# A graph attention kernel, layer 0: the sum that one block hands to the next is rescaled on ScalarE, in eight copies, instead of on VectorE

## The chip, the cores and the metric

The kernel runs on one core of one Trainium2 chip. The metric is the device time of one execution, in microseconds (us). Engines are called PE (TensorE matmul), DVE (VectorE), ACT (ScalarE), POOL (GpSimd) and SP (SyncE), as in the profile.

## What is computed

Two graph layers run over 12,500 nodes with 256 features and 200,000 edges, which are sorted by destination node. Both begin with a layer norm and a ReLU, and their output is added to x. Cut to what matters here, layer 0 is:

```python
Q = (h @ Wq).reshape(n, H, HD); K = ...; V = ...          # H = 8 heads, HD = 32
score = einsum('ehd,ehd->eh', K[src], Q[dst]) / sqrt(HD) + edge_bias
m = segment_max(score, dst)
ex = exp(score - m[dst])
denom = segment_sum(ex, dst)
out = segment_sum((ex / denom[dst])[:, :, None] * V[src], dst)
out = out.reshape(n, DIM) @ Wp + bp                        # then two layer norms around an FFN
```

Layer 1 is a graph attention of the same form, with scores `leaky_relu(el[src] + er[dst])` of one number per head, so it needs no product of rows of 256. In both layers a node's edges may lie on both sides of a border between two pieces of the work, so partial sums are carried across.

## The kernel before

**Stages.** The trace shows five stages: the tables of K, V and Q (to about 375 us), the edges of layer 0 (375 to 2660), a dense stage per tile of nodes with the output projection, the FFN and the tables of layer 1 (to 3660), the edges of layer 1 (to 5780), and a final stage. The change is in the edges of layer 0.

**Blocks and steps.** Edges are taken in spans of 256 (two chunks of 128). A step is one span against one tile of 128 nodes; a block is 8 steps (`ST`); there are 880 steps and 110 blocks (`NB`) per layer. POOL gathers the rows of a span from `kv_tab` by indirect DMA, SP loads the tile's Q rows and hands over the landed spans.

**What a block does in layer 0.** For each step PE spreads Q rows over the edges (`spread`, writes `bank<-qs,oht`), DVE multiplies them with the K rows (`product`, tile `prod`) and sums per head (`reduce`, tile `sred`). After 8 steps `scores` writes `S`; then a chain that passes between PE, DVE and ACT finds the running maximum of each node over the block (PE turns `S`; DVE `chunk_scans`; PE turns three columns; ACT copies the row to `wlf`; DVE `row_scans` writes `U`, `Y`, `ct`; ACT `entering`, PE `columns`, DVE `whole_scans`, DVE `below_maximum`), and ACT `weights` takes the exponential, `ex`. ACT `rescale` and `factors` make `rm`, one factor per node and head: by how much the sum of the last block shrinks since the maximum has grown. DVE `weigh` multiplies the V rows with `ex` (tile `ev`), PE `agg` sums them by node with a one-hot matrix (`bank<-ev,oh`) and DVE `add` (L1299) writes `acc` = the step before's sum, if it is of the same tile, plus the bank. ACT also makes the one-hot matrices (`distances` writes `absd`, `onehots` writes `oh`, `turned` copies their transposes to `oht`) and stores `acc` by DMA.

**Carried sums.** The first `add` of a block takes its previous sum from `accr` (128x264: 8 heads of 32 values and one denominator). `accr` is the last `acc` of the block before, times `rm`. DVE's `rescaled` (L1276) makes it in one instruction, and signals `resc`.

**Order.** Nothing is scheduled by a tool. Each engine's function `edge_phase` writes its own stream, in order: `turn(B)` runs over `s` = 0 to 7 and, for each `s`, works on block B's products, on A = B - 1 (its chain, its first weights and sums) and on B - 2 (its last weights and sums). The engines meet by semaphores alone. At `s` = 6 DVE does the product of step 6 of B, `rescaled(A)`, the weights of step 2 of A, the sum of products, and the add of step 0 of A. On ACT at `s` = 6 come `links(B)` (tile `ats`, waits for PE's transpose of `arep`), `first_node(B+1)` (two activations on 128x1), `turned`, four `distances`, and a store of sums; at `s` = 7 come the `onehots`.

Of the kernel before, what the change touches and what calls it, by code (L numbers as in the profile page):

```python
# [23 lines left out]
ACT = mybir.ActivationFunctionType  # L24
# [3 lines left out]
N, D, H, E = 12500, 256, 8, 200000  # L28
HD = D // H
# [6 lines left out]
ST = 8  # L36
CH = 2 * ST
RW = CH + 1
NB = -(-(NSPAN + NT) // ST)
# [55 lines left out]
def step_at(B, s):  # L95

    return B.on(s // ST), s % ST
# [38 lines left out]
def build(nc, x, last, edges, span_src, Wq, Wk, Wv, Wp, bp, g1, b1n, g2, b2n, W1, b1, W2, b2,  # L136
          Wl, bl, Wg, al, ar, gb, out):
    ctx = ExitStack()
    with ctx:
        def sb(name, shape, dt=F32):  # L140
            return ctx.enter_context(nc.sbuf_tensor(name, shape, dt))
# [53 lines left out]
        acc = sb("acc", [P, 2, ST, HV])  # L195
        accr = sb("accr", [P, HV])
# [15 lines left out]
        rm = sb("rm", [P, 2, H])  # L212
# [76 lines left out]
        E_ = {}  # L289
# [290 lines left out]
        def _(act):  # L580
            def copy(o, i_, s):
                act.activation(o, i_, ACT.Copy).then_inc(s, 1)  # L582
# [65 lines left out]
            def factors(B):  # L648

                act.wait_ge(E_["r_mm"], B.c + 1)  # L650
                act.wait_ge(E_["oh0_made"], 2 * B.c + 2)
                act.activation(rm[:, B.par, :], bank[7][:, 392:392 + H], ACT.Identity, scale=oh0[:, B.par, 0:1],  # L652
                               bias=oh0[:, B.par, 1:2]).then_inc(E_["rm_made"], 1)

            def carried(B):

                copy(wlf[0:1, 1, 0:H * RW].rearrange("p (h c) -> p h c", c=RW)[:, :, 0],
                     U[0:1, 0:H * RW].rearrange("p (h c) -> p h c", c=RW)[:, :, CH], E_["carried"])
# [7 lines left out]
            def row_values(B):  # L666
                act.wait_ge(E_["rows_mm"], B.c + 1)
                copy(wlf[0:1, :, 1:].rearrange("p q (h c) -> p q h c", c=RW)[:, :, :, 0:CH],
                     bank[7][0:1, 0:3 * P].rearrange("p (q h c) -> p q h c", q=3, c=CH), E_["rows_cp"])
# [9 lines left out]
            def rescale(B):  # L679

                act.wait_ge(E_["row"], ROW * B.c + 3)
                act.activation(rx[:, :], ct[:, :], ACT.Relu).then_inc(E_["rx_made"], 1)
                act.wait_ge(E_["rx_made"], B.c + 1)
                act.activation(rexp[:, :], rx[:, :], ACT.Exp, scale=-1.0).then_inc(E_["r_exp"], 1)

            def weights(B):
                act.wait_ge(E_["dmade"], B.c + 1)
                act.activation(ex[:, B.par, :], df[:, :], ACT.Exp).then_inc(E_["ex_made"], 1)  # L688
# [14 lines left out]
            def edge_phase(layer):  # L703
                def turn(B):
                    A = B.on(-1)
                    for s in range(ST):
                        if s == 1 and A.live:
                            row_values(A)
                        if s == 2 and A.live:
                            rescale(A)  # L710
                        if s == 4 and A.live:
                            factors(A)
                        if s == 4 and B.live:
                            link_rows(B)
                        if s == 6 and B.live:
                            links(B)
                            if B.on(1).live:
                                first_node(B.on(1))
                        if s % 2 == 0:
                            C, r = step_at(B, s + 4)  # L720
                            if C.live and layer == 0:
                                turned(C, r // 2)
                            C, r = step_at(B, s + 6)
                            if C.live:
                                distances(C, r // 2)
                        else:
                            C, r = step_at(B, s + 5)
                            if C.live:
                                onehots(C, r // 2)
                        C, r = step_at(B, s - 15)  # L730
                        if C.live and r % 4 == 3:
                            sum_store(layer, C, r // 4)
                        if layer == 1:
                            C, r = step_at(B, s + 4)
                            if C.live:
                                er_rows(C, r)
                        if s == 1 and A.live:
                            entering(A)
                            carried(A)
                        if s == 3 and A.live:  # L740
                            weights(A)

                z = Blk(0, layer)
                if layer == 1:
                    for s in range(4):
                        er_rows(z, s)
                for g in range(3):
                    distances(z, g)
                    onehots(z, g)
                for g in range(2 if layer == 0 else 0):  # L750
                    turned(z, g)
                first_node(z)
                for b in range(NB + 2):
                    turn(Blk(b, layer))
# [297 lines left out]
        def _(dve):  # L1052
# [36 lines left out]
            for c in range(LC):  # L1089
                w = min(2 * P, NS - c * P)  # L1090
# [181 lines left out]
            def rescaled(B):  # L1272
                dve.wait_ge(E_["rm_made"], B.c + 1)
                if B.n:
                    dve.wait_ge(E_["accd"], B.c * ST)
                V.tensor_tensor(hv(accr[:, :]), hv(acc[:, 1 - B.par, ST - 1, :]),  # L1276
                                rm[:, B.par, :].unsqueeze(2).to_broadcast([P, H, HD + 1]),
                                ALU.mult).then_inc(E_["resc"], 1)
# [11 lines left out]
            def add(layer, B, s):  # L1290
                dve.wait_ge(E_["agg"], B.c * ST + s + 1)
                if s:
                    prev = acc[:, B.par, s - 1, :]
                    dve.wait_ge(E_["accd"], B.c * ST + s)
                else:
                    prev = accr[:, :]
                    dve.wait_ge(E_["resc"], B.c + 1)
                    wait(dve, acs[layer][B.par], 32 * B.half)
                V.scalar_tensor_tensor(acc[:, B.par, s, :], prev, same[:, B.n * ST + s:B.n * ST + s + 1], sums_bank(B, s),  # L1299
                                       ALU.mult, ALU.add).then_inc(E_["accd"], 1)  # L1300

            def edge_phase(layer):
                at = {}

                def turn(B):
                    A = B.on(-1)
                    for s in range(ST):
                        V_, v = step_at(B, s - 12)
                        W_, w = step_at(B, s - 14)
                        if B.live:  # L1310
                            if layer == 0:
                                product(B, s, at[B.n][s])
                            else:
                                el_er(B, s, at[B.n][s])
                        C, r = step_at(B, s + 6)
                        if layer == 1 and C.live:
                            members(C, r)
                        if s == 3 and A.live:
                            below_maximum(A)
                        if s == 6 and A.live:  # L1320
                            rescaled(A)
                        if V_.live:
                            weigh(layer, V_, v, at[V_.n][v])
                        if s == 5 and B.on(1).live:
                            at.pop(B.n - 2, None)
                            at[B.n + 1] = slots(layer, (B.n + 1) * ST)
                        if s == 0 and A.live:
                            chunk_scans(A)
                        if s == 2 and A.live:
                            whole_scans(A)  # L1330
                        if B.live:
                            if layer == 0:
                                reduce(B, s)
                            elif s == 7:
                                leaky(B)
                        if s == 1 and A.live:
                            row_scans(A)
                        if W_.live:
                            add(layer, W_, w)
                        if s == 7 and B.live:  # L1340
                            scores(layer, B)

                at[0] = slots(layer, 0)
                if layer == 1:
                    for s in range(6):
                        members(Blk(0, 1), s)
                for b in range(NB + 2):
                    turn(Blk(b, layer))
# [160 lines left out]
```

## Time and profile before

| What | Value |
|---|---|
| Time, median of 3 runs | 5992.57 us (5990.07 to 6003.05) |
| Time of the profiled execution | 5990.54 us |
| Its span | 5988.6 us |
| Mean granted TensorE clock | 0.896 of full |
| Busy: PE, DVE, ACT, POOL | 91%, 82%, 53%, 63% |
| DVE `accr<-acc,rm` (L1276), both layers | 220 of 427 ns, 93.9 us |
| ACT `absd<-lane,dlocs` (L621), both layers | 3520 of 389 ns, 1112.9 us |

"Busy" is an average over stages with different limits. A timeline row gives a start in us from the span's start, how long the group lasted in us, the engine, the line of the kernel, the operation with output and inputs, how many instructions are merged (x4), and in brackets the idle time before it and what ended it. A window row gives the busy time of each engine in a stretch and PEclk, the granted clock of TensorE: 1.00 is 2.4 GHz, 0.50 is 1.2 GHz.

### The profile page before, as it was taken

The numbers are of one execution on the slowest core, as the hardware profiler recorded it, in microseconds if no ns is written. First come the engines' busy times: TensorE is split into PE (matmuls) and PEld (weight loads), VectorE is DVE, ScalarE is ACT, GpSimd is POOL, SyncE is SP. The second block draws the span as 40 slices with busy tenths as digits, with TensorE's granted clock in tenths as the row PEclk, the third lists the DMA queues.
The fourth block names the chain that finished last, engine by engine and source line by source line (L and its number), as shares of the span: only waits on it lengthen the run. The fifth ranks groups of instructions, "written<-read, shape, count | busy, mean of one in ns | idle before, by whom it ended". The sixth has DMA issues, their size and how long they took to land.

```text
span 5988.6 us, 127287 instructions
## 1 busy us (share of the span) xinstructions
PE 5460.7 (91%) x26094; PEld 4327.4 (72%) x26094; DVE 4924.3 (82%) x12464; ACT 3152.8 (53%) x10275; POOL 3747.5 (63%) x4022
## 2 busy tenths in 40 slices
PE   8978888888888888888999998999999999999988
PEld 5556666666666666667999996777777777777766
DVE  4469999999999999996777775887888788878864
ACT  3446666666566566643333334555555555655533
POOL 1147776666667666644444446777777777777733
PEclk9999999999999999999999997777777777767789
DMA  5668898888888888872222224777777777777767
GB/s 177 212 222 290 286 290 284 286 287 282 287 283 288 286 284 283 288 234 83 85 85 85 84 83 140 221 218 222 218 220 218 219 218 218 220 218 219 218 201 230
DMA packets 723026, 1313.61 MB, mean 219 GB/s; under 512 B 109088, under 2 KB 502132, under 8 KB 722421
## 3 DMA queue, kind: packets, MB, share of 16 engines
q0 software_dynamic: 200192, 634.41, 36.8%
q1 hardware_dynamic: 444802, 422.18, 23.4%
q10 hardware_dynamic: 77426, 250.73, 10.9%
q14 instruction: 444, 3.63, 0.2%
q8 instruction: 162, 2.65, 0.2%
HBM read 964.16 MB, written 342.73 MB: 218 GB/s over the span
## 4 chain that ended last, share of the span: by engine, by line
PE 37%; DVE 30%; issue 18%; POOL 5%; DMA 4%; DVEq 3%; SPq 2%; ACT 2%; POOLq 1%; ACTq 0%
PE bank L816 35%; DVE sred L1199 7%; DVE prod L1193 7%; DVE ev L1284 5%; DVE acc L1299 4%; POOL Gf L525 3%; DMA Gf<-ft_tab,srcs 3%; PE bank L819 2%; POOL Gf L576 1%; DVE U L1251 1%; DVE Y L1252 1%; DVE scan L1261 1%; DVEq L1181 1%; DVEq L1284 1%; DVE scan L1239 1%
## 5 line engine op out<-in xcount | busy, mean ns | idle before, releaser
L816 PE MATMUL bank<-ev,oh 128*128 128x264 f32 x7040 | 2310.6, 459 | 88.7 <-DVE ev L1284 88.0
L525 POOL DMA_INDIRECT Gf<-kv_tab,srcs x1564 | 1570.4, 1004 | 724.1 <-issue 480.1
L525 POOL DMA_INDIRECT Gf<-ft_tab,srcs x1564 | 1598.9, 1022 | 483.2 <-issue 401.8
L816 PEld LDWEIGHTS bank<-ev,oh 128*128 128x128 f32 x7040 | 1480.0, 223 | 346.0 <-DVE ev L1284 123.4
L816 PE MATMUL bank<-Gf 128*128 128x128 f32 (+3 forms) x6480 | 1263.8, 346 | 22.1 <-ACT Gf L805 15.6
L1284 DVE TENSOR_TENSOR ev<-Gf,ex 128x528 f32<-128x528 f32 x1760 | 1232.9, 701 | 2.1 <-ACT ex L688 1.4
L816 PE MATMUL bank<-qs,oht 128*128 128x256 f32 x3520 | 954.8, 394 | 226.9 <-DVE prod L1193 226.6
L816 PEld LDWEIGHTS bank<-Gf 128*128 128x128 f32 x6480 | 967.2, 192 | 221.0 <-issue 98.5
L621 ACT ACTIVATE absd<-lane,dlocs 128x128 f32<-128x128 f32 x3520 | 1112.9, 389 | 4.0 <-DVE bms L1166 3.5
L816 PEld LDWEIGHTS bank<-qs,oht 128*128 128x128 f32 x3520 | 599.5, 190 | 437.6 <-issue 371.8
L1299 DVE SCALAR_TENSOR_TENSOR acc<-acc,same,bank 128x264 f32<-128x264 f32 x1540 | 736.0, 478 | 34.2 <-PE bank L816 30.8
L502 POOL TENSOR_TENSOR vr<-vr,mhalf 128x1 f32<-128x1 f32 x392 | 248.4, 634 | 717.6 <-DVE vr L1375 419.3
L626 ACT ACTIVATE oh<-absd,ones 128x512 f32<-128x512 f32 x880 | 631.6, 718 | 10.9
L1193 DVE TENSOR_TENSOR prod<-Gf,bank 128x512 f32<-128x512 f32 x880 | 597.9, 679 | 18.7 <-SPq L387 18.4
L1199 DVE TENSOR_REDUCE sred<-prod 128x16 f32<-128x512 f32 x880 | 593.9, 675 | 0.3
L582 ACT ACTIVATE oht<-bank 128x512 f32<-128x512 f32 x440 | 261.2, 594 | 300.0 <-PE bank L819 292.4
L816 PEld LDWEIGHTS bank<-erq,prod 128*128 128x128 f32 x1760 | 365.6, 280 | 62.5 <-issue 26.5
L770 ACT ACTIVATE Gf<-bank,Gf 128x128 f32<-128x128 f32 x784 | 223.7, 369 | 289.4 <-PE bank L816 289.4
L816 PE MATMUL bank<-erq,prod 128*128 128x8 f32 x1760 | 353.7, 311 | 14.6 <-DVE sred L1215 14.2
L652 ACT ACTIVATE rm<-bank,oh 128x8 f32<-128x8 f32 x220 | 78.6, 357 | 528.1 <-PE bank L816 525.1
L816 PEld LDWEIGHTS bank<-erq,oht 128*128 128x128 f32 x1760 | 269.5, 213 | 56.4 <-issue 25.4
L663 ACT ACTIVATE ats<-bank 128x128 f32<-128x128 f32 x220 | 61.0, 277 | 472.1 <-PE bank L819 472.1
(160 smaller groups left out, 6183.6 us busy)
## 6 DMA issues: line engine op xcount, KB each, us to landing
sums<-acc ACTq DMA_DIRECT2D x440, 528.0 KB
qs<-q_tab SPq DMA_DIRECT2D x880, 128.0 KB
qs<-dst_tab SPq DMA_DIRECT2D x880, 128.0 KB
Gf<-sums SPq DMA_DIRECT2D x196, 132.0 KB, 2.1
kv_tab<-Gf SPq DMA_DIRECT2D x98, 260.0 KB, 2.1
Gf<-in_x SPq DMA_DIRECT2D x196, 128.0 KB, 2.1
Gf<-kv_tab,srcs POOLq DMA_INDIRECT x1564
Gf<-ft_tab,srcs POOLq DMA_INDIRECT x1564
```

The source lines that it names most:

```text
L502: pool.tensor_tensor(vr[:, 2 * k + 1:2 * k + 2], vr[:, 2 * k:2 * k + 1], mhalf[:, :], ALU.pow).then_inc(done, 1)
L525: pool.indirect_dma_start(out=rows[layer][:, m % SLOTS[layer], k, :], out_offset=None, in_=tab, in_offset=bass.IndirectOffsetOnAxis(ap=src ...
L582: act.activation(o, i_, ACT.Copy).then_inc(s, 1)
L621: act.activation(absd[:, g % 2, k, :], lane[:, :], ACT.Abs, scale=-1.0, bias=dloc[:, B.n, 4 * g + k:4 * g + k + 1]).then_inc(E_["ohd"], 1)
L626: act.activation(oh[:, B.tri, 4 * g:4 * g + 4, :].rearrange("p c n -> p (c n)"), absd[:, g % 2, :, :].rearrange("p c n -> p (c n)"), ACT.R ...
L770: act.activation(gT[:, f * P:(f + 1) * P], bank[2 + f // 4][:, (f % 4) * P:(f % 4 + 1) * P], ACT.Gelu, bias=v_b1[:, f:f + 1]).then_inc(S_[ ...
L816: return nc.tensor.matmul(o, a, r, start=first, stop=end)
L819: return nc.tensor.transpose(o, i_, ident[:, :])
L1193: V.tensor_tensor(prod[:, s % 2, :, :], step_rows(0, at)[:, :, 0:D], bank[2 + s % 2][:, :].rearrange("p (k n) -> p k n", k=2), ALU.mult).t ...
L1199: V.tensor_reduce(hc(sred[:, :])[:, :, 2 * s:2 * s + 2].rearrange("p h c -> p c h"), prod[:, s % 2, :, :].rearrange("p k (h w) -> p k h w" ...
L1284: V.tensor_tensor(ev[:, s % 4, :, :].rearrange("p k (h w) -> p k h w", h=H), val.rearrange("p k (h w) -> p k h w", h=H), hc(ex[:, B.par, : ...
L1299: V.scalar_tensor_tensor(acc[:, B.par, s, :], prev, same[:, B.n * ST + s:B.n * ST + s + 1], sums_bank(B, s), ALU.mult, ALU.add).then_inc(E ...
```

## The change

In layer 0, DVE's `rescaled` is left out. ACT gets a `rescaled` of its own with eight activations, one per head: each copies 33 columns of the last `acc` to `accr` with the factor `rm[:, head]` as its scale operand, and adds one to `resc`. ACT does this at `s` = 6, after the `distances` and the store. The first add of a block is written at the start of `s` = 7 instead of at the end of `s` = 6, and waits for all eight signals. Layer 1 keeps DVE's instruction; only its counts of `resc` start at 8 x 110.

```diff
+            def rescaled(B):
+                act.wait_ge(E_["rm_made"], B.c + 1)
+                if B.n:
+                    act.wait_ge(E_["accd"], B.c * ST)
+                for h in range(H):
+                    cols = slice(h * (HD + 1), (h + 1) * (HD + 1))
+                    act.activation(accr[:, cols], acc[:, 1 - B.par, ST - 1, cols], ACT.Copy,
+                                   scale=rm[:, B.par, h:h + 1]).then_inc(E_["resc"], 1)
...
                         if s == 3 and A.live:
                             weights(A)
+                        if s == 6 and A.live and layer == 0:
+                            rescaled(A)
...
                     prev = accr[:, :]
-                    dve.wait_ge(E_["resc"], B.c + 1)
+                    dve.wait_ge(E_["resc"], H * (B.n + 1) if layer == 0 else H * NB + B.n + 1)
...
+                        if s == 7 and A.live and layer == 0:
+                            add(layer, A, 0)
                         if B.live:
                             if layer == 0:
                                 product(B, s, at[B.n][s])
...
-                        if s == 6 and A.live:
+                        if s == 6 and A.live and layer == 1:
                             rescaled(A)
...
-                        if W_.live:
+                        if W_.live and (w or layer == 1):
                             add(layer, W_, w)
```

DVE's instructions from `s` = 6 to the product of `s` = 7 in a block of layer 0, before (`ISA` is the preparation of an address, names in brackets are the semaphores waited for):

```order
L1193 TENSOR_TENSOR prod<-Gf,bank 128x512
L1276 TENSOR_TENSOR accr<-acc,rm 128x264 [waits accd,rm_made]
L1284 ISA
L1284 TENSOR_TENSOR ev<-Gf,ex 128x528
L1199 TENSOR_REDUCE sred<-prod 128x2x8 [waits prodd]
L1299 SCALAR_TENSOR_TENSOR acc<-accr,same,bank 128x264 [waits acs01,resc,agg]
L1193 ISA [waits qexp,rows_rdy]
L1193 TENSOR_TENSOR prod<-Gf,bank 128x512
```

and with the change (12 lines further down in the file):

```order
L1205 TENSOR_TENSOR prod<-Gf,bank 128x512
L1296 ISA
L1296 TENSOR_TENSOR ev<-Gf,ex 128x528
L1211 TENSOR_REDUCE sred<-prod 128x2x8 [waits prodd]
L1311 SCALAR_TENSOR_TENSOR acc<-accr,same,bank 128x264 [waits acs01,resc,agg]
L1205 ISA [waits qexp,rows_rdy]
L1205 TENSOR_TENSOR prod<-Gf,bank 128x512
```

The `accr` instruction is gone. The first add stands where it stood, between the sum of products of step 6 and the product of step 7: the end of one position and the start of the next are the same place in the stream.

ACT's instructions from the second half of `s` = 6 on, before:

```order
L621 ACTIVATE absd<-lane,dlocs 128x128 x4
L694 DMA sums<-acc 128x1056 [waits accd]
L626 ACTIVATE oh<-absd,ones 128x512 [waits ohd]
L582 ACTIVATE oht<-bank 128x512 [waits oh0_made,oht_tr]
L621 ACTIVATE absd<-lane,dlocs 128x128 x4
```

and with the change:

```order
L621 ACTIVATE absd<-lane,dlocs 128x128 x4
L704 DMA sums<-acc 128x1056 [waits accd]
L662 ACTIVATE accr<-acc,rm 128x33 [waits accd,rm_made]
L662 ACTIVATE accr<-acc,rm 128x33 x7
L626 ACTIVATE oh<-absd,ones 128x512 [waits ohd]
L582 ACTIVATE oht<-bank 128x512 [waits oh0_made,oht_tr]
```

The eight activations stand between four `absd` and the `oh` that is made of them; nothing else on ACT has moved.

## Rows read from the trace of the kernel before

**Rows 1.** Windows view, edges of layer 0 and layer 1: length, busy per engine, PEclk, DMA, GB/s.

```profile
800.00:2600.00 1800.00, 1596.15 (x7767) 1238.55 (x7768) 1793.51 (x3625) 1087.98 (x3192) 1230.53 (x1230) 1.00 0.89 285
3660.00:5780.00 2120.00, 1970.46 (x8185) 1565.27 (x8186) 1680.27 (x4751) 1229.01 (x4512) 1603.23 (x1570) 0.72 0.76 216
```

**Rows 2.** Chain of waits that ended last, 1500 to 1545 us, shares by line.

```profile
by line: DVE sred L1199 23.4%; DVE prod L1193 21.2%; issue 16.3%; DVE acc L1299 10.9%; DVE ev L1284 8.9%; DVE scan L1239 2.7%; DVEq L1284 2.1%; DVE scan L1241 2.1%; DVE accr L1276 1.9%; DVE scan L1261 1.8%; DVEq L1181 1.8%; DVE Y L1252 1.5%
```

**Rows 3.** Waits of DVE from 385 to 2640 us: total us, times, longest.

```profile
DVE prod L1193 <- SPq L387: 9.0, 7, 2.0
```

**Rows 4.** Timeline of DVE in one block of layer 0.

```profile
1515.06 0.48 DVE L1299 SCALAR_TENSOR_TENSOR acc<-acc,same,bank 128x264 f32<-128x264 f32 x1
...
1516.05 0.43 DVE L1276 TENSOR_TENSOR accr<-acc,rm 128x264 f32<-128x264 f32 x1
1516.39 0.70 DVE L1284 TENSOR_TENSOR ev<-Gf,ex 128x528 f32<-128x528 f32 x1
...
1517.61 0.48 DVE L1299 SCALAR_TENSOR_TENSOR acc<-accr,same,bank 128x264 f32<-128x264 f32 x1
...
1525.07 0.42 DVE L1251 TENSOR_TENSOR_SCAN U<-wlf 1x136 f32<-1x136 f32 x1
```

**Rows 5.** Timeline of ACT around the same place.

```profile
1511.80 0.36 ACT L652 ACTIVATE rm<-bank,oh 128x8 f32<-128x8 f32 x1 [1.95 <-PE bank L816]
...
1516.21 0.28 ACT L663 ACTIVATE ats<-bank 128x128 f32<-128x128 f32 x1 [1.31 <-PE bank L819]
...
1516.47 0.19 ACT L582 ACTIVATE oh<-oht 128x1 f32<-128x1 f32 x1
1516.57 0.28 ACT L640 ACTIVATE oh<-oht,ones 128x1 f32<-128x1 f32 x1
...
1516.75 0.58 ACT L582 ACTIVATE oht<-bank 128x512 f32<-128x512 f32 x1
1517.23 1.27 ACT L621 ACTIVATE absd<-lane,dlocs 128x128 f32<-128x128 f32 x4
...
1523.60 0.48 ACT L582 ACTIVATE wlf<-bank 1x384 f32<-1x384 f32 x1 [0.43 <-PE bank L819]
...
1532.68 0.36 ACT L652 ACTIVATE rm<-bank,oh 128x8 f32<-128x8 f32 x1 [1.95 <-PE bank L816]
```

**Rows 6.** Timeline of PE around the same place.

```profile
1517.31 1.05 PE L816 MATMUL bank<-ev,oh 128*128 128x264 f32 x4
1518.83 1.10 PE L816 MATMUL bank<-qs,oht 128*128 128x256 f32 x4 [0.47 <-DVE prod L1193]
...
1523.07 0.27 PE L819 MATMUL bank<-ident,wa 128*1 128x128 f32 x1
...
1530.34 1.10 PE L816 MATMUL bank<-qs,oht 128*128 128x256 f32 x4 [1.01 <-DVE prod L1193]
```

**Rows 7.** Windows view of short stretches at the start of layer 0 and in layer 1.

```profile
362.00:369.00 7.00, 2.41 (x8) 1.14 (x6) 6.79 (x9) 1.37 (x6) 0.00 (x0) 0.98 0.37 132
...
394.00:398.00 4.00, 1.96 (x12) 1.32 (x11) 1.97 (x5) 1.76 (x5) 2.92 (x4) 1.00 0.84 253
...
4504.00:4506.00 2.00, 1.54 (x8) 1.12 (x8) 1.96 (x7) 1.97 (x10) 1.39 (x3) 0.91 0.72 186
4506.00:4514.00 8.00, 7.66 (x23) 5.92 (x22) 6.92 (x19) 3.88 (x14) 6.32 (x6) 0.50 0.86 208
```

**Rows 8.** Timeline of PE at both levels of the clock, start of layer 0.

```profile
375.14 1.09 PE L819 MATMUL bank<-ident,oh 128*128 128x128 f32 x4 [3.30 <-ACT oht L582]
376.02 3.34 PE L816 MATMUL bank<-qs,oht 128*128 128x256 f32 x8
...
397.03 1.10 PE L816 MATMUL bank<-qs,oht 128*128 128x256 f32 x4 [2.04 <-DVE prod L1193]
```

**Rows 9.** Timeline of PE in layer 1, at the lower clock.

```profile
4512.19 2.11 PE L816 MATMUL bank<-ev,oh 128*128 128x264 f32 x4
4514.10 0.86 PE L816 MATMUL bank<-erq,prod 128*128 128x8 f32 x4
```

## The prediction

> **What bounds the kernel now.** First the windows, by stage. In the edges of layer 0 DVE is busy 1793.51 of 1800 us, PE 1596, POOL 1231, ACT 1088; the TensorE clock is granted in full, 1.00 [rows 1]. In the edges of layer 1 PE leads, with 0.72 granted [rows 1]; the change doesn't touch that stage. Then the chain of waits in a stretch of layer 0: it runs through DVE's instructions one after another, 1.9% of it `accr` [rows 2]. DVE's own waits say the same: the largest is 9.0 us in 2255 [rows 3]. So in layer 0 a block takes as long as DVE's list is: from one `rm` to the next it is 1532.68 - 1511.80 = 20.88 us [rows 5], and 110 blocks make the stage. Whatever is added to DVE's list, an idle stretch too, is paid 110 times. The last thing to read is where ACT and PE stand beside DVE at `s` = 6, for the change makes DVE wait for ACT there.
>
> **What is removed.** One DVE instruction per block: `accr` starts at 1516.05 and the next at 1516.39, so DVE gets 0.34 us back [rows 4], 110 x 0.34 = 37 us. Without it DVE would stand before its first add at 1517.61 - 0.34 = 1517.27. The add itself isn't moved: the listings show it between the same two neighbours. So no time is won there for ACT.
>
> **What is added: eight activations, and when they can start.** What they read is ready early: `rm` at 1511.80 + 0.36 [rows 5], the last `acc` at 1515.06 + 0.48 = 1515.54 [rows 4]. But ACT works in order. At that time it is waiting 1.31 us for PE's transpose, and goes on at 1516.21 with `ats`, then the two 128x1 activations, then the copy to `oht` at 1516.75 and four `absd` from 1517.23 for 1.27 us [rows 5]. One `absd` lasts 0.39 (the table's 389 ns), so its step is (1.27 - 0.39) / 3 = 0.29, the fourth starts at 1518.11 and the first copy at 1518.40. No row shows a 128x33 activation with a scale per partition. The nearest are activations with a bias per partition: on 128x1 the step is 1516.75 - 1516.57 = 0.18 and the length 0.28 [rows 5], on 128x128 0.29 and 0.39. A quarter of the way between them gives a step of 0.21 and a length of 0.31. The eighth ends at 1518.40 + 7 x 0.21 + 0.31 = 1520.18.
>
> **The stall.** DVE, ready at 1517.27, waits until 1520.18: 2.9 us idle against 0.34 us saved. Against today's start of the add, 1517.61, everything behind it comes 2.57 us later. Behind it in DVE's list stand the product of step 7 and all of the next block. Bounds: at the step of an activation without such an operand (1516.57 - 1516.47 = 0.10, length 0.19 [rows 5]) the eighth ends at 1519.29, +1.68; with no overlap at all and 0.36 each, as `rm` has [rows 5], at 1521.28, +3.67. I take 2.57, nearest to the rows of the same kind. Does the stall feed back and shrink? No: ACT's place hangs on PE, which is in step with DVE once per block, at `s` = 3, where it waits 1.01 us for `prod` [rows 6]. From there to `s` = 6 nothing changes, so the stall returns in every block: 110 x 2.57 = 283 us. ACT has idle time for 8 x 0.21 = 1.7 us more, and the `oh` behind them is needed only after DVE has moved on; I cost that, the longer hold on gathered rows and the DMA queues at nothing, since DVE's idle time covers them. If that cover were gone, ACT's 1.7 us would be the price.
>
> **What the stall does to PE's clock.** While DVE waits, PE runs out of work. Its sums end at 1517.31 + 1.05 = 1518.36, and the next matmuls start at 1518.83, behind `prod` [rows 6]; that start moves to 1521.40, a gap of 3.0 us in every block. In layer 0 the clock held through a wait of 2.04 us [rows 8], in a stretch with 1.96 us busy of 4 [rows 7]; it fell where PE was busy 2.41 of 7 us, and in layer 1 it falls with 1.54 of 2 us busy, but with small matmuls, and then stays at 0.50 for some 10 us [rows 7]. The new stretch, 1518.36 to about 1522.4, has 1 us busy of 4, which is less than any that held. So I expect falls. What one costs: from the first matmul after the stall to the turn of `wa` PE needs 1523.07 - 1518.83 = 4.24 us [rows 6]. At half clock a group of four Q products takes 3.34 / 2 = 1.67, the four transposes 376.02 - 375.14 = 0.88 [rows 8], a group of four sums 4514.10 - 4512.19 = 1.91 [rows 9]; the path holds two, one and two of them and a single transpose of 0.2: 3.34 + 0.88 + 3.82 + 0.2 = 8.2 us, 4.0 more. On it hangs `wlf`, ready at 1523.60 + 0.48 [rows 5], and on that DVE's `U` at 1525.07 [rows 4]: 1.0 us of slack. So a fall costs 3.0 us more in its block, and by `s` = 3 PE is in step again. Does it fall in every block? In layer 1 the falls don't keep one place in the block, so some blocks should escape; the stretch lies nearer to those that fell, and I take two blocks in three, 73: 73 x 3.0 = 219 us.
>
> The Trainium skill ("TensorE: Matmul & The Clock Gate", section "HAM oscillation — how this bites in real kernels") describes a loop whose waits of some microseconds between groups of matmuls make the clock fall again in every turn. That speaks against this change, and by it the clock falls in all 110 blocks, the third rival below. The row with 2.04 us alone doesn't agree, those of layer 1 do.
>
> **The sum.** 5990.5 of the profiled execution (2 us under the median of the runs) + 283 + 219 = 6493 us. Less than 0.2%, 12 us, can't be told from no change.
>
> **Rivals.**
> 1. The stall without the clock: the gap of 3.0 us is as harmless as that of 2.04 us was. 5990.5 + 283 = 6274. For it: layer 0 holds 1.00 throughout [rows 1] and PE is busy without a gap from the end of the stall. Against it: the busy share above. 0.26.
> 2. The clock falls in every block: 283 + 110 x 3.0 = 613, so 6604. For it: layer 1 has about one fall per block. 0.22.
> 3. The other side, faster: the copies are done before DVE comes for them, DVE only loses its instruction, 5990.5 - 37 = 5953. It decides at 1517.27: the first copy would have to start by 1515.5, when ACT still waits for PE. It would take a PE that is nearly 3 us further ahead in `s` = 5, or a much later DVE; PE's only wait that could give this is the 1.01 us at `s` = 3. 0.03. The Trainium skill ("Perfetto Trace Analysis", section "Optimizing Scalar/DVE Operations") says that offloading work to ScalarE may make sense where DVE is saturated. DVE is, and by that rule alone this rival is the result; it says nothing of when the other engine can begin.
> 4. The change doesn't do what it says: its second half doesn't (the add keeps its place). If ACT's lateness were just the 0.34 us gained, all would cancel and the time stay. 0.02.
>
> **Numbers.** My case, some blocks falling, has 0.42; rivals 0.26, 0.22, 0.03, 0.02; 0.05 is left for a slower time of another kind, as a lower clock for longer. The likeliest time is 6490. The range takes in the no-fall case with a copy step somewhat shorter (6210; its extreme would be 5990.5 + 110 x 1.68 = 6175) and the every-block case with copies somewhat dearer (6670; extreme 5990.5 + 110 x (3.67 + 3.0) = 6724). Slower by over 0.2%: 0.42 + 0.26 + 0.22 + 0.05 = 0.95; same 0.02; faster 0.03.
>
> **What the profile would show.** DVE idle before the add with `accr`, released by ACT, some 2.9 us each, 110 times; DVE's busy share in layer 0 down from 1.00 to about 0.8. Eight `accr` on ACT of 0.31 us behind `absd`. PE's wait for `prod` at that place 3 us instead of 0.47. A granted clock in layer 0 of 0.8 to 0.9 (73 falls of 10 us in 2750 us give 0.87, 110 give 0.81); at 1.00 rival 1 is right. Layer 1 and the dense stage as before. A DVE that doesn't wait there would overturn the forecast; so would a stall that isn't the same in each block, or layer 1 moving by more than some us.

## The result, and the profile after

The changed kernel takes 6385.3 us (median of 4 runs, 6379.8 to 6390.1) against 5994.1 us (median of 4 runs, 5990.1 to 6003.1): a factor of 1.0645, 95% interval 1.0632 to 1.0659. The factors here are estimated from all runs, so they can differ a little from the ratio of two medians, which is 1.0653 in this case. The profiled execution is one of these (6379.8 us, span 6377.9).

**Where the time went.** The windows of the kernel after, for the same stretch of layer 0 and for the edges of layer 1, which now begin at about 4060 us (columns as in rows 1):

```profile
800.00:2600.00 1800.00, 1475.55 (x6605) 1156.20 (x6604) 1515.46 (x3010) 1042.84 (x3306) 1012.45 (x1046) 0.92 0.80 243
...
4060.00:6170.00 2110.00, 1948.62 (x8172) 1543.92 (x8173) 1666.52 (x4747) 1221.73 (x4495) 1593.47 (x1565) 0.73 0.78 216
```

Beside [rows 1], DVE's busy time in 1800 us of layer 0 has fallen from 1793.5 to 1515.5 us and the granted clock from 1.00 to 0.92; layer 1 is as it was, with 0.73 for 0.72. The line of the first add gives the length of layer 0. First the kernel before, then the kernel after (count, duration, first and last start):

```profile
L1299 DVE SCALAR_TENSOR_TENSOR acc<-accr,same,bank x110: 468/479/486, 409.7 to 2678.3; 128x264 f32<-128x264 f32 x110
```

```profile
L1311 DVE SCALAR_TENSOR_TENSOR acc<-accr,same,bank x110: 487/489/490, 411.4 to 3070.8; 128x264 f32<-128x264 f32 x110
```

From the first of them to the last it is 2268.6 us before and 2659.4 after, 391 us more over 109 blocks, 3.59 us each. That is the whole of the loss.

**The stall.** Timeline of DVE at the same place of a block as [rows 4]: first the sum of products ahead of the first add in the kernel before, then the kernel after:

```profile
1517.01 0.68 DVE L1199 TENSOR_REDUCE sred<-prod 128x16 f32<-128x512 f32 x1
```

```profile
1508.22 0.48 DVE L1311 SCALAR_TENSOR_TENSOR acc<-acc,same,bank 128x264 f32<-128x264 f32 x1
...
1509.84 0.68 DVE L1211 TENSOR_REDUCE sred<-prod 128x16 f32<-128x512 f32 x1
1513.45 0.49 DVE L1311 SCALAR_TENSOR_TENSOR acc<-accr,same,bank 128x264 f32<-128x264 f32 x1 [2.94 <-issue]
...
1518.46 0.42 DVE L1251 TENSOR_TENSOR_SCAN scan<-ats,bank 128x128 f32<-128x128 f32 x1 [0.75 <-PE bank L831]
...
1537.95 0.49 DVE L1311 SCALAR_TENSOR_TENSOR acc<-accr,same,bank 128x264 f32<-128x264 f32 x1 [2.94 <-issue]
```

and ACT there, to be read beside [rows 5]:

```profile
1509.37 0.28 ACT L673 ACTIVATE ats<-bank 128x128 f32<-128x128 f32 x1 [1.31 <-PE bank L831]
...
1510.39 1.27 ACT L621 ACTIVATE absd<-lane,dlocs 128x128 f32<-128x128 f32 x4
1511.56 1.80 ACT L662 ACTIVATE accr<-acc,rm 128x33 f32<-128x33 f32 x8
```

The eight copies begin when the fourth `absd` lets them and end at 1511.56 + 1.80 = 1513.36; the add starts 0.09 us later. Before, it started 1517.61 - 1517.01 = 0.60 us behind the sum of products, now 1513.45 - 1509.84 = 3.61 us: 3.01 more, of which the profile shows 2.94 as idle (where DVE doesn't wait, an instruction starts some 0.08 us before the one ahead of it ends). The profile puts the wait down to "issue", that is to nothing it can name; the two timelines laid side by side say that it is ACT, and the experiments below confirm it. Two adds in a row show the same 2.94 us, and a block is now 1537.95 - 1513.45 = 24.50 us long.

**The clock.** PE at that place, beside [rows 6], and the windows around it:

```profile
1510.47 1.05 PE L828 MATMUL bank<-ev,oh 128*128 128x264 f32 x4
1514.84 1.61 PE L828 MATMUL bank<-qs,oht 128*128 128x256 f32 x4 [3.31 <-DVE prod L1205]
1516.25 1.96 PE L828 MATMUL bank<-ev,oh 128*128 128x264 f32 x4
```

```profile
1510.00:1514.00 4.00, 1.53 (x7) 0.97 (x6) 1.00 (x2) 3.98 (x15) 2.84 (x3) 1.00 0.89 274
1514.00:1515.00 1.00, 0.16 (x1) 0.19 (x2) 1.00 (x2) 0.00 (x0) 0.00 (x0) 1.00 1.08 325
1515.00:1516.00 1.00, 1.00 (x4) 0.80 (x4) 1.00 (x3) 0.00 (x0) 0.00 (x0) 0.64 0.96 337
1516.00:1517.00 1.00, 1.00 (x4) 0.80 (x3) 1.00 (x3) 0.00 (x0) 0.88 (x1) 0.50 0.51 204
...
1519.00:1520.00 1.00, 1.00 (x7) 0.86 (x6) 1.00 (x3) 0.90 (x3) 0.79 (x1) 1.00 0.63 129
```

PE idles 3.31 us (3.1 to 3.3 in nearly every block); just after it has begun again the clock falls to 0.50 (1.2 GHz), and three to four us later it is back at 1.00 (2.4 GHz). PEclk 0.92 over 1800 us means some 0.08 x 1800 / 0.5 = 288 us at the lower level. The trace's record of the clock has 74 such stretches there, one for every block, 297 us together, 4.0 us each; over all of layer 0 it has 110, again one for every block. DVE pays for them with waits for PE and, behind it, ACT:

```profile
DVE acc L1311 <- issue: 217.9, 74, 3.3
DVE scan L1251 <- PE bank L831: 46.4, 62, 1.2
DVE U L1263 <- ACT wlf L582: 13.2, 31, 0.6
```

(waits of DVE from 800 to 2600 us: total, times, longest). The second and third line didn't exist before. Divided by the 74 blocks they are 0.6 and 0.2 us: most of what a fall costs DVE comes at the first scan.

### The profile page after: what moved, and what is told of

Its sections match the earlier page's. It is cut to its first block and busy times, and to the rows that moved or that the text cites. A ratio compares the mean times of both kernels' runs of the same rounds, so it can differ in the third digit from the quotient of the medians.

```text
span 6377.9 us, 128057 instructions
## 1 busy us (share of the span) xinstructions
PE 5615.9 (88%) x26094; PEld 4460.1 (70%) x26094; DVE 4899.7 (77%) x12354; ACT 3326.8 (52%) x11155; POOL 3688.5 (58%) x4022
## 5 line engine op out<-in xcount | busy, mean ns | idle before, releaser
L828 PE MATMUL bank<-ev,oh 128*128 128x264 f32 x7040 | 2384.1, 471 | 92.9 <-DVE ev L1296 91.7
L525 POOL DMA_INDIRECT Gf<-kv_tab,srcs x1564 | 1516.1, 969 | 1163.3 <-DVE ev L1296 768.0
L828 PEld LDWEIGHTS bank<-ev,oh 128*128 128x128 f32 x7040 | 1528.8, 229 | 372.8 <-DVE ev L1296 127.4
L828 PE MATMUL bank<-qs,oht 128*128 128x256 f32 x3520 | 1022.1, 416 | 456.7 <-DVE prod L1205 456.5
L828 PEld LDWEIGHTS bank<-qs,oht 128*128 128x128 f32 x3520 | 648.1, 205 | 649.7 <-issue 580.3
L1311 DVE SCALAR_TENSOR_TENSOR acc<-accr,same,bank 128x264 f32<-128x264 f32 x220 | 107.4, 488 | 350.1 <-issue 312.0
```

The costliest lines, as they stand in the source:

```text
L525: pool.indirect_dma_start(out=rows[layer][:, m % SLOTS[layer], k, :], out_offset=None, in_=tab, in_offset=bass.IndirectOffsetOnAxis(ap=src ...
L828: return nc.tensor.matmul(o, a, r, start=first, stop=end)
```

## The experiments

The theory: ACT's copies end late because of what stands ahead of them in ACT's order; DVE's stall is the direct loss, and the clock's fall behind it a second, smaller one. The rivals are stated with each run. All factors below are against the kernel before on the same chip (medians 5991 to 5993 us).

**The clock alone.** PE's idle stretch is filled:

```diff
                         if C.live:
                             agg(C, r)
+                        if s == 6 and A.live and layer == 0:
+                            for _ in range(10):
+                                mm(bank[6][:, 3 * P:4 * P], ident[:, :], ones[:, :])
```

> The changed kernel with ten matmuls of 128x128 by ones, into an unused part of bank 6, put on PE behind the sums of s = 6, where PE now idles 3.2 us per block; no result changes. Theory A (the stall of DVE costs 2.7 us per block, and the fall of PE's clock behind it 0.9 us per block, seen as DVE's waits for PE before the first scan and before U): the granted clock of layer 0 is 1.00, these waits vanish, the stall of 2.94 us stays, about 6285 to 6295 us. Rival B (those waits come from the queues being out of step after the stall, not from the clock): as the changed kernel, 6385. Rival C (the matmuls lie on the path): above 6385.

Measured: 6279.9 us, factor 1.0476 (1.0458 to 1.0493). The window from 800 to 2600 us, and DVE's waits in it:

```profile
800.00:2600.00 1800.00, 1583.88 (x8405) 1279.60 (x8405) 1570.21 (x3136) 1085.95 (x3440) 1069.29 (x1088) 1.00 0.81 253
```

```profile
DVE acc L1314 <- issue: 224.0, 76, 3.3
DVE acc L1314 <- PE bank L828: 0.3, 1, 0.3
```

The clock is at 1.00, the waits for PE are gone, the stall is unchanged (224.0 / 76 = 2.95 us). Theory A, and it splits the loss: the falls cost 6385.3 - 6279.9 = 105 us, 0.96 per block (101 us by the two factors), and the stall 6279.9 - 5992.7 = 287 us, 2.61 per block. More work for PE made the kernel faster.

**One copy instead of eight.**

```diff
-                for h in range(H):
-                    cols = slice(h * (HD + 1), (h + 1) * (HD + 1))
-                    act.activation(accr[:, cols], acc[:, 1 - B.par, ST - 1, cols], ACT.Copy,
-                                   scale=rm[:, B.par, h:h + 1]).then_inc(E_["resc"], 1)
+                act.activation(accr[:, :], acc[:, 1 - B.par, ST - 1, :], ACT.Copy,
+                               scale=rm[:, B.par, 0:1]).then_inc(E_["resc"], H)
```

> The changed kernel with one activation of 264 columns instead of eight of 33; it takes head 0's factor for all heads, so the rescaling of the other seven is left out. Theory A (the stall is the time by which ACT's copies end late): the copy ends some 1.2 us earlier, the stall falls from 2.94 to about 1.7 us, the gap on PE to about 2 us, at which the clock held in the kernel before; 110 x (1.25 + 0.9) = 236 us off, about 6150. Rival B (clock falls all the same): 110 x 1.25 off, 6248. Rival C (the late start alone counts, not the number of copies): 6385.

Measured: 6141.1 us, factor 1.0238 (1.0221 to 1.0255). Timeline of ACT, then of DVE, one block:

```profile
1501.61 1.27 ACT L621 ACTIVATE absd<-lane,dlocs 128x128 f32<-128x128 f32 x4
1502.77 0.51 ACT L660 ACTIVATE accr<-acc,rm 128x264 f32<-128x264 f32 x1
```

```profile
1503.37 0.49 DVE L1309 SCALAR_TENSOR_TENSOR acc<-accr,same,bank 128x264 f32<-128x264 f32 x1 [1.64 <-PE bank L826]
```

PE in the same block, and a line of its waits from 800 to 2600 us:

```profile
1501.69 1.05 PE L826 MATMUL bank<-ev,oh 128*128 128x264 f32 x4
1504.60 1.10 PE L826 MATMUL bank<-qs,oht 128*128 128x256 f32 x4 [1.86 <-DVE prod L1203]
```

```profile
PE bank L826 <- DVE prod L1203: 276.2, 243, 2.2
```

One activation over the same columns takes 0.51 us instead of 1.80, the stall falls by 2.94 - 1.64 = 1.30, and the clock is granted at 1.00 from 800 to 2600 us: theory A. PE's gap is 1.86 us here and 1.9 us in 79 of 81 blocks; the 2.2 us of the waits is a single one. The profile puts DVE's wait down to PE in this kernel, but PE's sums end at 1502.74 and the copy at 1503.28, and the add starts 0.09 us behind the copy, as it did behind the eight. It still loses 148 us, for the start is as late as before. So the splitting makes somewhat under half of the stall (1.30 of 2.94 us), the place the rest.

**Sixteen copies.** Eight into a tile that nobody reads in layer 0, then the eight; `resc` counts sixteen per block:

```diff
-                for h in range(H):
...
+                for o in (er_all, accr):
+                    for h in range(H):
```

> The changed kernel with sixteen copies: eight into a tile that nobody reads, then the eight. Theory A (the stall is ACT's time until the last copy, and no idle time hides any of it): 8 x 0.21 = 1.7 us more per block, 187 us, and more from a clock that is low for longer, so 6570 to 6700. Rival B (ACT's idle time hides copies): 6385.

Measured: 6623.2 us, factor 1.1050 (1.1032 to 1.1068). That is 237.9 us over the changed kernel, 2.16 per block: 1.7 for the copies (the stall is 311.3 / 67 = 4.65 us in the waits below, 1.7 more), the rest for a lower clock: DVE's waits for PE before the first scan are 71.6 / 67 = 1.07 us per block, against 46.4 / 74 = 0.63 in the changed kernel.

```profile
DVE acc L1312 <- issue: 311.3, 67, 4.7
DVE scan L1252 <- PE bank L832: 71.6, 67, 1.2
DVE U L1264 <- ACT wlf L582: 14.9, 30, 0.6
```

None of ACT's idle time, 40% of layer 0, hides a single copy.

**The add really later.** The product of step 7 goes first:

```diff
-                        if s == 7 and A.live and layer == 0:
-                            add(layer, A, 0)
                         if B.live:
                             if layer == 0:
                                 product(B, s, at[B.n][s])
                             else:
                                 el_er(B, s, at[B.n][s])
+                        if s == 7 and A.live and layer == 0:
+                            add(layer, A, 0)
```

> The changed kernel with a block's first add written behind the product of step 7 instead of ahead of it. Theory A: DVE does 0.6 us of other work before it waits, the stall falls to 2.3 us, and PE has its next product in time, so its long gap and the clock's fall go: 110 x (0.6 + 0.9) = 165 off, about 6220. Rival B (the clock falls all the same, since PE still gets less to do): only 66 off, about 6320.

Measured: 6242.7 us, factor 1.0416 (1.0399 to 1.0433). The stall is 183.5 / 78 = 2.35 us, as expected. But the clock was granted at 0.96, not 1.00:

```profile
800.00:2600.00 1800.00, 1511.50 (x6973) 1163.37 (x6972) 1593.22 (x3175) 1100.72 (x3490) 1080.89 (x1103) 0.96 0.82 256
```

```profile
1502.65 1.03 PE L828 MATMUL bank<-qs,oht 128*128 128x256 f32 x4
1505.90 1.45 PE L828 MATMUL bank<-ev,oh 128*128 128x264 f32 x4 [2.22 <-DVE ev L1296]
```

PE has its next product, but then waits 2.22 us for the weights behind the stalled add, and the clock falls in 48 of some 78 blocks. It costs little here: the only waits of DVE that come of it are 17.4 us in 1800, for `U`. The time lies between the two cases that I had written down, nearer to theory A, and the part of it that said the clock would hold was wrong.

**The copies earlier, halfway.** Behind `first_node`, ahead of `turned` and the `absd`:

```diff
                             if B.on(1).live:
                                 first_node(B.on(1))
+                        if s == 6 and A.live and layer == 0:
+                            rescaled(A)
...
-                        if s == 6 and A.live and layer == 0:
-                            rescaled(A)
```

> The changed kernel with the eight copies between first_node(B+1) and turned at s = 6: behind ACT's wait for PE's transpose, but ahead of the copy to oht and the four absd (1.65 us). Theory A (the loss goes with the start of the copies, one for one): the stall falls from 2.94 to 1.3 us, the clock holds since PE's gap is under 2 us; 110 x (1.3 + 0.1 - 0.34) = 117 us over the kernel before, about 6110. Rival B (oht comes late now and PE waits for it): above 6150.

Measured: 6099.4 us, factor 1.0172 (1.0157 to 1.0188). ACT, and the add:

```profile
1526.75 0.28 ACT L673 ACTIVATE ats<-bank 128x128 f32<-128x128 f32 x1 [1.31 <-PE bank L831]
...
1527.30 0.52 ACT L662 ACTIVATE accr<-acc,rm 128x33 f32<-128x33 f32 x2
1527.65 0.34 ACTq L704 DMA_DIRECT2D sums<-acc  x1
1527.72 1.38 ACT L662 ACTIVATE accr<-acc,rm 128x33 f32<-128x33 f32 x6
```

```profile
1529.19 0.49 DVE L1311 SCALAR_TENSOR_TENSOR acc<-accr,same,bank 128x264 f32<-128x264 f32 x1 [1.30 <-PE bank L828]
```

A start 1.64 us earlier takes 1.64 us off the stall, one for one; the copy to `oht` that comes later for it holds nobody up. The clock is granted at 1.00 from 800 to 2600 us, with a gap of 1.5 us on PE. The profile names PE for DVE's wait again, but the add starts 0.09 us behind the last copy (1527.72 + 1.38 = 1529.10), as in the other versions.

**The copies ahead of ACT's wait.** The same two lines, now ahead of `links(B)`:

```diff
+                        if s == 6 and A.live and layer == 0:
+                            rescaled(A)
                         if s == 6 and B.live:
                             links(B)
...
-                        if s == 6 and A.live and layer == 0:
-                            rescaled(A)
```

> The changed kernel with ACT's eight copies ahead of links(B) at s = 6, so that they run while ACT waited 1.3 us for PE. Theory A (the place of the copies in ACT's order makes the whole loss): they start when the last acc is there and end some 1.9 us later, 0.1 to 0.3 us behind DVE; the clock holds; per block 0.34 us saved and up to 0.3 lost, 5955 to 5990 us, that is at or up to 0.6% below the kernel before. Rival B (copies on ACT cost wherever they stand, since ats, oht and absd behind them come 1.2 us later and PE or DVE wait for them): above 6010.

Measured: 5984.9 us, factor 0.9988 (0.9979 to 0.9998). ACT, then DVE:

```profile
1512.47 1.39 ACT L662 ACTIVATE accr<-acc,rm 128x33 f32<-128x33 f32 x6 [0.73 <-DVE acc L1311]
1513.68 0.34 ACTq L704 DMA_DIRECT2D sums<-acc  x1
1513.77 0.52 ACT L662 ACTIVATE accr<-acc,rm 128x33 f32<-128x33 f32 x2
```

```profile
1513.51 0.68 DVE L1211 TENSOR_REDUCE sred<-prod 128x16 f32<-128x512 f32 x1
1514.37 0.49 DVE L1311 SCALAR_TENSOR_TENSOR acc<-accr,same,bank 128x264 f32<-128x264 f32 x1 [0.18 <-issue]
```

The copies start as soon as the last `acc` is there, and 0.18 us of stall is left. That is why only 7 us are gained: the add starts 14.37 - 13.51 = 0.86 us behind the sum of products instead of 0.60, so 0.27 of the 0.34 us are lost again. The same eight activations, moved ahead of eight others, are 400 us of difference. Rival B falls: nothing behind them on ACT made anyone wait.

**Early copies and the later add**, the two edits above together:

> As the kernel with early copies, and the first add written behind the product of step 7, which gives the copies 0.6 us more. Theory A: DVE doesn't wait at all, the full 0.34 us per block is saved, 5994 - 37 = 5957 us. Rival B (what is left in the early kernel isn't DVE's wait for the copies): same as the early kernel.

Measured: 5971.9 us, factor 0.9960 (0.9947 to 0.9974), the fastest version that leaves nothing out: it beats both kernels. DVE no longer waits for ACT, but the kernel gained 20 us of the 37.

**What the instruction cost at most.** In the kernel before, `accr` is cleared once, and in layer 0 there is no rescaling anywhere and no wait for it (the main one of the three edits):

```diff
-                        if s == 6 and A.live:
+                        if s == 6 and A.live and layer == 1:
                             rescaled(A)
```

> The kernel before without the rescaling of the carried sums in layer 0 (accr is cleared once, so a node's sums across two blocks are wrong there). It measures the removed instruction alone, the most that any placement of the copies can win. Theory A (DVE's list is the bound, its step was 0.34 us): 37 us less, 5957. Rival B (another bound lies close behind DVE): less than 20 us.

Measured: 5966.8 us, factor 0.9950 (0.9936 to 0.9964), 25 us off. So even a free rescaling doesn't give 37. DVE's waits in this kernel, 800 to 2600 us:

```profile
DVE prod L1194 <- SPq L387: 15.2, 11, 1.9
```

It is the wait for landed rows. The kernel before had none of it in this window, and 9.0 us from 385 to 2640 us [rows 3]; over that stretch it is 28.3 us in this kernel, and 24.8 in the version with early copies and later add. So 19 and 16 us of the 37 go to it in the profiled executions, which were slower ones (5980.0 and 5980.2 us). DVE is now fast enough to meet the gathers, a second bound close behind the first, between the two cases that I had written down. DVE's 0.34 us per block were right: the instruction's step is gone from its timeline in both.

**Does the clock bound layer 1?** There PE is busy 93% of the time [rows 1] at a mean clock of 0.72, and ten matmuls whose result nobody reads had just held the clock in layer 0. On top of the fastest version, ten (2, 3, 3, 2 at `s` = 0 to 3), or six (3 and 3 at `s` = 1 and 2):

```diff
+                        if layer == 1 and A.live:
+                            for _ in range({0: 2, 1: 3, 2: 3, 3: 2}.get(s, 0)):
+                                mm(bank[0][:, 0:P], ident[:, :], ones[:, :])
```

> The kernel with early copies and the later add, and in layer 1 ten matmuls of 128x128 by ones per block into bank 0, which that layer doesn't use: on PE behind the sums, 2, 3, 3, 2 of them at s = 0 to 3, where PE is least busy before the clock falls; no result changes. Theory A (a fall of the clock is caused by what PE does before it, in layer 1 as in the changed layer 0, and PE at half clock bounds layer 1): the granted clock of layer 1 rises from 0.72 to near 1.00, a block takes what DVE and the landing rows allow, 15.5 to 17 us instead of 18.8, 200 to 360 us less, 5610 to 5770. Rival B (the fall has another cause): clock 0.72 and ten more matmuls at 0.4 us on the path, above 6000.

> As the kernel with ten such matmuls per block in layer 1, but six: three each at s = 1 and 2. Theory A: if six are enough, as fast or faster than with ten; if not, falls in some of the blocks and a clock between 0.72 and 1.00, 5700 to 5900. Rival B (another cause): 0.72, above 5980.

Measured: 6010.0 us (1.0032, 1.0021 to 1.0043) and 6005.6 us (1.0023, 1.0013 to 1.0033), so 38 and 34 us slower than without them. The clock did rise, to 0.93 and 0.87 from 4000 to 5600 us, and the time did not fall. Both of my cases are wrong in part: the falls do hang on what PE does before them, since more matmuls there made them fewer and shorter (in the edges of layer 1 the trace's record has 90 falls, 1010 us together, without them and 54, 317 us, with ten), but they don't bound layer 1. First the version without these matmuls, then with ten, windows and then POOL's waits from 4000 to 5600 us:

```profile
4000.00:5600.00 1600.00, 1472.12 (x6231) 1161.71 (x6232) 1271.61 (x3626) 937.83 (x3452) 1234.49 (x1200) 0.75 0.77 218
```

```profile
4000.00:5600.00 1600.00, 1387.45 (x7799) 1181.55 (x7798) 1254.00 (x3567) 929.48 (x3403) 1240.87 (x1179) 0.93 0.77 215
```

```profile
POOL Gf L525 <- issue: 314.6, 1032, 0.3
POOL Gf L525 <- DMA Gf<-ft_tab,srcs: 31.1, 102, 0.3
POOL Gf L525 <- DVE ev L1299: 13.7, 45, 0.3
```

POOL: 1240.9 busy and 314.6 "issue" between two gathers, where it waits for nobody, are 1555 of 1600 us; the other two lines are pauses of the same 0.3 us, and with them it is the whole 1600. It issues gathers without any other pause, 1.3 us each, and 1564 of them are layer 1. The kernel before has the same there (1232.8 + 304.4 + 37.8 + 25.3 = 1600). The 34 to 38 us that were lost are there as well: a gather takes 1051 ns in the version with ten matmuls and 1029 without, 1564 x 0.022 = 34 us, and from the first add of a block to the last one layer 1 is 2096.8 us instead of 2062.3. Why a gather takes longer then isn't shown. The busy shares hide it, since POOL is shown at 77% and PE at 92% in the version without these matmuls.

## Why the prediction was right, and where its size was off

The time forecast was 6490 us, the measured one 6385; slower, and within the range.

- **The bound and the removed instruction:** right for layer 0. "In the edges of layer 1 PE leads" was a reading of busy shares, and wrong: POOL's gathers bound it, which cost nothing here since the change doesn't touch that stage. DVE's list was the time of layer 0, and the instruction was worth 0.34 us per block. What I left out is that the gathers stood so close behind: as a gain it would have been 25 us and not 37.
- **The add isn't moved:** right; DVE's order at that place is that of before without `accr`.
- **The copies:** a step of 0.21 and a length of 0.31 us were read off activations of another width. Measured: eight in 1.80 us (1.78 forecast), a mean of 315 ns each.
- **The stall:** 2.9 us forecast, 2.94 measured; net 2.57 per block forecast, 2.61 measured with the clock held, over all 110 blocks. In the block shown, counted from start to start as the forecast was, the add comes 3.01 us late and net 3.01 - 0.34 = 2.67; that is 0.10 more than forecast, mostly the 0.09 us between the last copy and the add, which I had at nothing. The step "ACT's place hangs on PE, so the stall returns in every block" held: it never shrinks.
- **The clock falls:** right in kind, wrong twice in size. I took two blocks in three, and it was all of them; I took 3.0 us per fall, and it was 0.96. The second error is the larger. The step that failed is "then stays at 0.50 for some 10 us", taken from layer 1. Behind the stall PE is fully busy, and the clock came back after 4.0 us; so the clock of layer 0 was 0.92 and not 0.8 to 0.9 (and by my own figures 110 falls would give 0.80, not 0.81). The path to `wa` took 1520.65 - 1514.84 = 5.8 us for my 8.2, against 4.24 before, and after the 1.0 us of slack little is left; most of the cost arises earlier, at the first scan (0.75 us in the timeline above), which I had skipped. 73 x 3.0 = 219 us against 110 x 0.96 = 105: that is the distance between forecast and result. The two errors pull in opposite directions, so a part of the closeness is luck: with the right count and my price it would have been 6604, 219 us too high.
- **The Trainium skill's loop** whose waits make the clock fall in every turn ("TensorE: Matmul & The Clock Gate", section "HAM oscillation — how this bites in real kernels"): the trace agrees, one fall for each of 74 blocks. By it the count would have been right, and at my price per fall the time further off.
- **Rival 1**, the stall without the clock, is the filled kernel: 6280 for my 6274. **Rival 3**, copies in time, is nearly the early one, and fully the one with the later add. It was possible by another order on ACT: I had the condition right, a start by 1515.5, and "when ACT still waits for PE" was the free time to use. The Trainium skill says that offloading to ScalarE from a saturated DVE may make sense ("Perfetto Trace Analysis", section "Optimizing Scalar/DVE Operations"). It does then, by 7 us, and by 20 with the later add; as the change placed the copies it cost 391.

What stays open: why, with the add behind the product, the clock fell in six blocks of ten, when PE's gap is 2.2 us in nearly all of them. It fell in every block at 3.1 to 3.3 us, in none at 1.9 us (the kernel with one copy, but for a single gap of 2.2 us) or at the 2.04 us in [rows 8], and at 2.2 us these runs show both. It wasn't tried whether fewer than ten matmuls hold it in layer 0.

## What to carry to other kernels

Work moved from a saturated engine to an idle one costs nothing only if the idle engine's time lies where the result is wanted. Read its timeline at that place: what stands ahead of the new instructions in its order, and what that waits for; the busy share (here 53%) says nothing of it. Put the moved work ahead of a wait of its engine when its inputs are already there, and before that price the second bound: here it cut the possible gain from 37 to 25 us.

## What the runs showed of the hardware

- TensorE's clock fell in every block behind an idle stretch of 3.1 to 3.3 us between fully busy ones, in 48 of some 78 blocks behind one of 2.2 us, and in none of the kernel whose PE waits 1.9 us there; in the first case it was back at 2.4 GHz after 4.0 us on average, where in layer 1, with smaller matmuls, it stays down for some 10 us. Ten matmuls into an unused part of PSUM held it, and saved 105 us.
- A clock of 0.75 on the engine with the highest busy share can be without any cost: raised to 0.93, layer 1 was no faster, since POOL's issue of gathers, 1.3 us each, bounds it.
- An activation with a factor per partition costs mostly its start: one over 33 columns lasts 0.32 us (0.21 from one to the next in a row of eight), one over 264 columns 0.51 us. Eight of the first take 1.80 us.
- ACT's signal reaches a waiting DVE quickly: in four versions the add starts 0.08 or 0.09 us behind the profiled end of the last copy.
